# Sums written by the same matmuls as the weighted values, and the MLP as a third interleaved stream

## What was changed

The arrays `v1` and `v2` have 32 columns for each head: 16 of values and 16 that were zero. These are now one, so a head's matmul in `weigh` writes 16 rows of weighted values and 16 rows of sums; the matmuls of `sums` are gone. A strip of 32 partitions holds an even and an odd head; their results no longer add up in one place but stand in two halves of the bank. ScalarE copies the odd head's half with a 0/1 column as scale, VectorE adds the even head's half (values into `outT`, sums into `sumT`), takes the reciprocal, exchanges the 16 rows within each strip by a shuffle, and GpSimd multiplies.

The third normalisation and the MLP leave stream B and become stream C, with buffers and semaphores of their own. Stream C runs a turn later: a turn of the main loop now has C of pair i - 1, B of pair i and A of pair i + 1. There are two turns ahead of the loop (A; then B with A) and two behind it (C with B; then C). The order of the pieces within a turn and the table of banks are written anew on all engines, and waits that another wait implies are left out.

```diff
-CREDIT = ("hT", "h3_lo", "k1_done", "k2_done", "v1_done", "v2_done", "q_split", "nmax", "aug", "ex", "iv", "mu", "res",
-          "gelu", "y_stored", "xb", "xhat")
+CREDIT = ("h3_lo", "gelu", "res3")
...
-        PRE, MORE, LAST = range(3)
...
+        PRE0, PRE1, MORE, LAST1, LAST2 = range(5)
+        ALIVE = {PRE0: ("A",), PRE1: ("AB", "A"), MORE: ("ABC", "ABC"), LAST1: ("BC", "ABC"), LAST2: ("C", "BC", "ABC")}
...
+            def divide_out(i, u):
+                pool.wait_ge(S["turned"], at("turned", i, u + 1))
+                nc.gpsimd.tensor_tensor(outT[:, u % 2], outT[:, u % 2], sumT[:, u % 2], ALU.mult).then_inc(S["mu"], 1)
...
+            def odd_parts(i, u):
+                act.wait_ge(S["pv"], at("pv", i, u + 1))
+                if u >= 2:
+                    act.wait_ge(S["pr"], at("pr", i, u - 1))
+                nc.scalar.activation(sumT[:, u % 2], bank("pv", u)[:, D:2 * D], ACT.Copy, scale=halves[:, 0:1]) \
+                    .then_inc(S["odd"], 1)
+                nc.scalar.activation(outT[:, u % 2], bank("pv", u)[:, D:2 * D], ACT.Copy, scale=halves[:, 1:2]) \
+                    .then_inc(S["odd"], 1)
...
             def recips(i, u):
-                dve.wait_ge(S["sm"], at("sm", i, u + 1))
-
-                if u >= 2:
-                    dve.wait_ge(S["pr"], at("pr", i, u - 1))
-                nc.vector.reciprocal(recT[:, u % 2], bank("sm", u)[:, 0:D]).then_inc(S["iv"], 1)
-
-            def scale_out(i, u):
-                dve.wait_ge(S["pv"], at("pv", i, u + 1))
+                dve.wait_ge(S["odd"], at("odd", i, 2 * u + 2))
+                nc.vector.scalar_tensor_tensor(out=sumT[:, u % 2], in0=bank("pv", u)[:, 0:D], scalar=halves[:, 1:2],
+                                               in1=sumT[:, u % 2], op0=ALU.mult, op1=ALU.add).then_inc(S["merged"], 1)
+                nc.vector.scalar_tensor_tensor(out=outT[:, u % 2], in0=bank("pv", u)[:, 0:D], scalar=halves[:, 0:1],
+                                               in1=outT[:, u % 2], op0=ALU.mult, op1=ALU.add).then_inc(S["merged"], 1)
+                dve.wait_ge(S["merged"], at("merged", i, 2 * u + 1))
+                nc.vector.reciprocal(sumT[:, u % 2], sumT[:, u % 2]).then_inc(S["iv"], 1)
+            def turn_sums(i, u):
                 dve.wait_ge(S["iv"], at("iv", i, u + 1))
-                nc.vector.tensor_tensor(recT[:, u % 2], bank("pv", u)[:, 0:D], recT[:, u % 2], ALU.mult) \
-                    .then_inc(S["mu"], 1)
+                nc.vector.memset(wait_pad[:, 2:3], 0.0)
+                nc.vector.stream_shuffle(sumT[:, u % 2], sumT[:, u % 2], list(range(16, 32)) + list(range(16))) \
+                    .then_inc(S["turned"], 1)
...
                 b = u % 2
                 dve.wait_ge(S["pr"], at("pr", i, u + 1))
                 dve.wait_ge(S["xb"], at("xb", i, u + 1))
-                nc.vector.tensor_tensor(xres[:, b, :], bank("pr", u)[:, 0:D], xres[:, b, :], ALU.add) \
+                if u >= 2 and not is_first(i):
+                    dve.wait_ge(S["y_stored"], at("y_stored", i - 1, 32))
+                dst = xres3 if u >= 2 else xres
+                nc.vector.tensor_tensor(dst[:, b, :], bank("pr", u)[:, 0:D], xres[:, b, :], ALU.add) \
                     .then_inc(S["res"], 1)
 
-            def residual_last(i, b):
-                dve.wait_ge(S["pr"], at("pr", i, 5 + b))
-                dve.wait_ge(S["xb"], at("xb", i, 5 + b))
-                nc.vector.tensor_tensor(xres[:, b, :], bank("dn", b)[:, 0:D], xres[:, b, :], ALU.add) \
-                    .then_inc(S["res"], 1)
-
-            def gelu_high(i, n):
-                dve.wait_ge(S["gelu"], at("gelu", i, 2 * n + 2))
+            def residual_last(h, b):
+                dve.wait_ge(S["dn"], at("dn", h, 4 + b))
+                dve.wait_ge(S["xb3"], at("xb3", h, b + 1))
+                nc.vector.tensor_tensor(xres3[:, b, :], bank("dn", b)[:, 0:D], xres3[:, b, :], ALU.add) \
+                    .then_inc(S["res3"], 1)
...
-            nc.vector.memset(ones[:], 0.0).then_inc(S["folds_done"], 1)
             nc.vector.memset(nmax_t[:], 0.0)
-            nc.vector.memset(v1[:], 0.0)
-            nc.vector.memset(v2[:], 0.0)
+            nc.vector.memset(v1[:], 1.0)
+            nc.vector.memset(v2[:], 1.0)
...
-            def strips(dst, values, u):
-
-                for t in range(T1):
-                    for p in range(2):
-                        for s in range(4):
-                            m = nc.tensor.matmul(dst[STRIP * s:STRIP * s + STRIP, t * T:(t + 1) * T], values(8 * t + 2 * s + p),
-                                                 pts[:, s, 2 * t + p, :], start=(p == 0), stop=(p == 1))
-                return m
-
-            def sums(i, u, mode):
-
-                free("sm", u, mode)
-                pe.wait_ge(S["ex"], at("ex", i, 4 * u + 4))
-                strips(bank("sm", u), lambda h: ones[:, h % 2].rearrange("p q d -> p (q d)"), u).then_inc(S["sm"], 1)
-
             def weigh(i, u, mode):
...
                 v = v2 if att else v1
-                strips(bank("pv", u), lambda h: v[:, b, h, :], u).then_inc(S["pv"], 1)
+                for p in range(2):
+                    for t in range(T1):
+                        for s in range(4):
+                            m = nc.tensor.matmul(heads("pv", u)[STRIP * s:STRIP * s + STRIP, 2 * p + t, :],
+                                                 v[:, b, 8 * t + 2 * s + p, :], pts[:, s, 2 * t + p, :], start=True, stop=True)
+                m.then_inc(S["pv"], 1)
 
             def attended(i, u, mode):
-                free("pr", u, mode)
+                free("pr", u, mode, ("mu", u + 1))
                 pe.wait_ge(S["mu"], at("mu", i, u + 1))
                 for t in range(T1):
-                    m = nc.tensor.matmul(bank("pr", u)[:, 0:D], recT[:, u % 2, t * T:(t + 1) * T], wpo[:, u // 2, t, :],
+                    m = nc.tensor.matmul(bank("pr", u)[:, 0:D], outT[:, u % 2, t * T:(t + 1) * T], wpo[:, u // 2, t, :],
                                          start=(t == 0), stop=(t == T1 - 1))
                 m.then_inc(S["pr"], 1)
 
-            def up(i, n, mode):
-                free("up", n, mode)
-                pe.wait_ge(S["h3_lo"], at("h3_lo", i, 2))
...
+            def turn_x3(h, b, mode):
+                free("x3T", b, mode)
+                pe.wait_ge(S["xhat3"], at("xhat3", h, b + 1))
+                for k in range(KT):
+                    m = nc.tensor.transpose(bank("x3T", b)[:, k * T:(k + 1) * T], xhat3[:, b, k * P:(k + 1) * P], ident[:])
+                m.then_inc(S["x3T"], 1)
...
+                if "B" in ALIVE[mode][0]:
+                    scores(i, 0, mode)
+                if "C" in ALIVE[mode][0]:
+                    up(h, 0, mode)
+                    up(h, 1, mode)
+                    up(h, 2, mode)
+                if "B" in ALIVE[mode][0]:
+                    scores(i, 1, mode)
+                    turn_max(i, 0, mode)
+                if "C" in ALIVE[mode][0]:
+                    up(h, 3, mode)
+                    down(h, 0, mode)
+                    down(h, 1, mode)
+                if "B" in ALIVE[mode][0]:
+                    scores_turned(i, 0, mode)
                     values1(i, 0, mode)
-                    scores(i, 0, mode)
...
-            turn(None, 0, PRE)
-            with nc.Fori(0, TURNS - 1, engines=(pe.engine,), hint_back_edge=True) as i:
-                turn(i, i + 1, MORE)
-            turn(TURNS - 1, None, LAST)
+            turn(None, None, 0, PRE0)
+            turn(None, 0, 1, PRE1)
+            with nc.Fori(1, TURNS - 1, engines=(pe.engine,), hint_back_edge=True) as i:
+                turn(i - 1, i, i + 1, MORE)
+            turn(TURNS - 2, TURNS - 1, None, LAST1)
+            turn(TURNS - 1, None, None, LAST2)
```

More of the change, by code:

```diff
@@ new lines, in decoder_kernel @@
+        use("s", 0, 5, "nmax", 1, "B")
+        use("s", 1, 1, "nmax", 2, "B")
+        use("s", 2, 0, "nmax", 3, "B")
+        use("s", 3, 6, "nmax", 4, "B")
+        use("up", 0, 2, "gelu", 2, "C")
+        use("up", 1, 5, "gelu", 4, "C")
+        use("up", 2, 3, "gelu", 6, "C")
+        use("s", 4, 7, "nmax", 5, "B")
+        use("s", 5, 6, "nmax", 6, "B")
+        use("s", 6, 0, "nmax", 7, "B")
+        use("s", 7, 1, "nmax", 8, "B")
+        use("mT", 0, 5, "aug", 1, "B")
+        use("up", 3, 4, "gelu", 8, "C")
@@ new lines, in decoder_kernel @@
+        use("q0", 2, 4, "q0_done", 3, "A")
+        use("pt0", 0, 7, "pts0", 1, "A")
+        use("k0", 3, 0, "k0_done", 4, "A")
+        use("xT", 2, 2, "hT", 3, "B")
+        use("v0", 0, 4, "v0_done", 1, "A")
+        use("q2", 0, 7, "q_split", 3, "B")
+        use("q0", 3, 6, "q0_done", 4, "A")
+        use("pr", 1, 4, "res", 2, "B")
+        use("pt0", 1, 0, "pts0", 2, "A")
+        use("s", 8, 3, "nmax", 9, "B")
+        use("s", 9, 7, "nmax", 10, "B")
+        use("s", 10, 2, "nmax", 11, "B")
@@ new lines, in decoder_kernel @@
+        use("sT", 10, 5, "ex", 11, "B")
```

(127 more changed lines are left out.)

873 lines of the change are left out of this document (415 added, 458 removed).

## The computation

```python
# block 0: cross-attention, heads of 64
h = layernorm(x, gamma, beta)
Q, K, V = heads(h @ Wq), heads(context @ Wk), heads(context @ Wv)     # 16 heads of 64
attn = softmax(Q @ K.T, axis=-1) * 64 ** -0.5
x = x + (attn @ V) @ Wo + bo
# block 1: decoder block, heads of 16
h = layernorm(x, ln1_w, ln1_b)
q, k, v = heads(h @ qkv_w + qkv_b)
attn = softmax(masked(q @ k.T * 16 ** -0.5, causal and key padding), axis=-1)
x = x + (attn @ v) @ proj_w + proj_b
h = layernorm(x, ln2_w, ln2_b)
q, k, v = heads(h @ q_w + q_b), heads(enc @ k_w + k_b), heads(enc @ v_w + v_b)
attn = softmax(masked(q @ k.T * 16 ** -0.5, key padding), axis=-1)
x = x + (attn @ v) @ out_w + out_b
h = layernorm(x, ln3_w, ln3_b)
x = x + gelu(h @ mlp1_w + mlp1_b) @ mlp2_w + mlp2_b
```

## Where the time went without the edit

| | kernel before |
|---|---|
| profiled execution | 1454.04 us, span 1452.3 us |
| TensorE matmuls busy | 1346.7 us (93%) |
| TensorE weight loads busy | 1198.7 us (83%) |
| VectorE busy | 1008.5 us (69%) |
| ScalarE busy | 766.1 us (53%) |
| GpSimd busy | 312.7 us (22%) |
| chain that ended last | TensorE 89%, issue 3%, ScalarE 3%, VectorE 2% |
| mean granted TensorE clock | 0.989 |

### Its profile

How to read it: one execution, slowest core, us unless ns; L and a number is a source line. 1 busy time by engine, 2 the same in 40 slices (tenths; PEclk the granted TensorE clock), 3 DMA queues, 4 the chain that set the end, 5 groups by cost and what they waited for, 6 DMA issues and landing times.

```text
span 1452.3 us, 46703 instructions
## 1 busy us (share of the span) xinstructions
PE 1346.7 (93%) x18091; PEld 1198.7 (83%) x18107; DVE 1008.5 (69%) x2435; ACT 766.1 (53%) x1786; POOL 312.7 (22%) x426
## 2 busy tenths in 40 slices
PE   2689999999999999999999999999999999999966
PEld 1568898888889888888888888888888888888856
DVE  4436867676776868677686767768686777867664
ACT  3055556555564655556465555645565555546412
POOL 3021312212221221122122122212212221312200
PEclk9999999999999999999999999999999999999988
DMA  7100000000100000010000000010000001000000
GB/s 226 38 16 18 2 25 3 9 19 2 26 2 25 3 9 19 2 26 2 25 3 9 19 6 22 2 26 2 16 12 9 19 2 26 2 11 2 9 3 8
DMA packets 41686, 25.50 MB, mean 18 GB/s; under 512 B 24188, under 2 KB 40096, under 8 KB 41504
## 3 DMA queue, kind: packets, MB, share of 16 engines
q1 hardware_dynamic: 40896, 22.04, 5.6%
q0 software_dynamic: 608, 0.54, 0.1%
HBM read 18.38 MB, written 4.19 MB: 16 GB/s over the span
## 4 chain that ended last, share of the span: by engine, by line
PE 89%; issue 3%; ACT 3%; DVE 2%; POOL 1%; DMA 1%; SPq 0%; POOLq 0%; ACTq 0%; DVEq 0%
PE bank L1238 26%; PE bank L1475 9%; PE bank L1258 7%; PE bank L1378 6%; PE bank L1265 6%; PE bank L1318 5%; PE bank L1338 5%; PE bank L1465 5%; PE bank L1500 4%; PE bank L1437 4%; PE bank L1327 4%; PE bank L1401 2%; PE bank L1429 2%; PE bank L1679 1%; PE bank L1371 1%
## 5 line engine op out<-in xcount | busy, mean ns | idle before, releaser
L669 ACT ACTIVATE pts<-bank,key_add 128x512 f32<-128x512 f32 x256 | 156.8, 688 | 126.3 <-PE bank L1465 125.0
L522 POOL TENSOR_TENSOR rstd_t<-vare,minus_half 128x1 f32<-128x1 f32 x96 | 54.4, 566 | 733.8 <-DVE vare L804 733.6
L516 POOL TENSOR_TENSOR probs<-probs,rec 128x512 f32<-128x512 f32 x128 | 135.7, 1060 | 269.8 <-DVE rec L840 268.2
L907 DVE TENSOR_REDUCE nmax_t<-bank 128x4 f32<-128x512 f32 x256 | 163.0, 685 | 30.6 <-PE bank L1437 30.6
L624 ACT ACTIVATE probs<-bank,nmax_t 128x128 f32<-128x128 f32 x512 | 144.5, 383 | 17.6 <-DVE nmax_t L833 16.1
L632 ACT ACTIVATE pts_t<-bank 128x512 f32<-128x512 f32 x128 | 76.6, 598 | 111.6 <-PE bank L1327 111.6
L833 DVE TENSOR_REDUCE nmax_t<-bank 128x4 f32<-128x512 f32 x128 | 86.4, 687 | 56.2 <-PE bank L1318 56.2
L925 DVE RECIPROCAL recT<-bank 128x256 f32<-128x256 f32 x64 | 112.3, 1754 | 16.9 <-PE bank L1475 16.9
L898 DVE TENSOR_SCALAR q<-bank,halves_q,half_bias 128x128 f32<-128x128 f32 x256 | 87.4, 404 | 26.9 <-PE bank L1378 25.2
L838 DVE TENSOR_REDUCE sum<-probs 128x4 f32<-128x512 f32 x128 | 85.3, 666 | 14.0 <-ACT probs L624 13.7
L1318 PE MATMUL bank<-k,q 64*128 64x128 f32 x1024 | 74.1, 284 | 17.2 <-ACT pts L669 14.9
(11 more groups left out here) (207 smaller groups left out, 3972.2 us busy)
## 6 DMA issues: line engine op xcount, KB each, us to landing
x_in<-in_x_dram SPq DMA_DIRECT2D x16, 256.0 KB, 3.0
out_dram<-xres SPq DMA_DIRECT2D x32, 128.0 KB, 2.4
c_in<-in_ctx_dram SPq DMA_DIRECT2D x16, 192.0 KB, 3.3
stage<-in_L_xattn_mlp_w_dram SPq DMA_DIRECT2D x2, 1024.0 KB, 6.8
c_in<-in_ctx_dram SPq DMA_DIRECT2D x16, 64.0 KB, 2.2
stage<-in_L_xattn_Wq_dram SPq DMA_DIRECT2D x1, 1024.0 KB, 10.5
stage<-in_L_xattn_Wo_dram SPq DMA_DIRECT2D x8, 128.0 KB, 9.7
m_in<-in_mask_BxS_bf_dram SPq DMA_DIRECT2D x64, 16.0 KB, 5.9
```

The lines of the kernel that those rows point to most:

```text
L516: nc.gpsimd.tensor_tensor(probs0[:, g % 3], probs0[:, g % 3], rec0[:, g % 4, :].unsqueeze(2).to_broadcast([P, 4, T]), ALU.mult) \
L669: nc.scalar.activation(pts[:, s].rearrange("p h q -> p (h q)"), bank("sT", 4 * u + s)[:], ACT.Exp, bias=key_add[:, u // 2, u % 2:u % 2 + 1 ...
L907: nc.vector.tensor_reduce(nmax_t[:, :, s, :, 0], bank("s", 4 * u + s)[:].rearrange("p (t r k) -> p t r k", t=T1, r=2), AX, ALU.max, negate ...
```

## Forecast, written ahead of the run

The prediction took TensorE to bound the kernel and summed 1453.6 - 70 (matmuls with ones) - 5 (idle time) - 3 (end) to about 1376 us, range 1356 to 1398 us.

## Timing with the edit

Run time went down by 5.0%.

The changed kernel took 1381.63 us (median of four executions, 1380.32 to 1382.47), the kernel before 1453.93 us on the same chip: a ratio of 0.9503, 95% interval 0.9484 to 0.9521, so 72.3 us less.

A forecast was written before the change was run, and what follows sets the result against it.

The forecast's parts named there:

- TensorE bounds the kernel: Steady stretch, 700 to 1300 us: TensorE busy 584.8 of 600 us, so work taken from it comes back almost in full.
- 70 us for the removed matmuls: Matmuls multiplying exponentials by ones: their 70.0 us of TensorE time counted as saved, the 5.9 us of idle before them not.
- 5 us from idle time in the loop: Holding the MLP back one turn gives independent matmuls; of some 30 us TensorE idle in all, 5 us expected back.
- 3 us gained at the end: At the end, the previous pair's MLP fills part of TensorE's idle; last MLP alone, last attention's chains longer: 3 us counted.
- The path grows by about 3 us a unit, hidden: Path from values to projection, 64 units: grows by about 3 us each, behind other TensorE work.
- The strongest case for slower, waits before the projections (1472 us): In-order TensorE waits for half of the 3 us added to each of 64 paths: 96 us, about 1472 us; slower 0.03.
- the estimate of 500 to 700 ns: GpSimd multiply replacing one on VectorE: 0.5 to 0.7 us, half the 512-column multiply or somewhat more.

## Looking back

### Why the prediction was nearly right, and which of its terms were not

Forecast were 1376 us (1356 to 1398); measured were 1381.63 us. The main cause of the gain is the TensorE work that is no longer issued: the 1024 matmuls that multiplied exponentials by ones. Issuing as many matmuls of the same kind again in the changed kernel brought 70.2 us back (1451.82 us) and cancelled the gain. With the third stream and the new order kept and only the sums taken the old way the kernel took 1441.16 us: of the 72.3 us the new sums bring about 60, the stream and the order about 12. The gain needs an order that hides the longer path from values to projection: in the two orders of two streams that were tried the new sums made the kernel slower.

- **TensorE bounds the kernel: right.** TensorE was busy 584.8 of 600 us in the loop before and 592.79 of 600 us after. VectorE, ScalarE and GpSimd together got 147 us more work (55.8, 40.7 and 50.1 us), and the time still fell by 72.3 us.
- **70 us for the removed matmuls: read off the wrong number, and too large by 10 to 16 us where the ones were taken out.** The 70 us were the busy time of the group, and busy intervals of matmuls that follow each other overlap: matmuls with ones that were busy for 1.08 us were followed by the next ones after 0.89 us. Their own time (each from its start to the next one's start) was 3.70 us a turn, 59 us in 16 turns. Left out of the old kernel with nothing else changed but the source of the reciprocal, they gave 53.5 us. Taken out in the new order, with the longer path in exchange, they gave 59.5 us. Put in a second time in the changed kernel, they cost 70.2 us, of which 56 us were own time and 0.90 us a turn a wait that came with them. The Trainium skill, "Perfetto Trace Analysis", section "Identifying the Most-Contended Engine", says that the busy share of matmuls is "not a good measure of how close you are to roofline", since they are pipelined; the trace agrees that they overlap, with 0.89 against 1.08 us.
- **5 us from idle time in the loop: too small.** Idle TensorE time fell from 2.09 to 0.65 us a turn, 20 us over the 14 turns of the loop. Of the 1.44 us, 0.66 came with the third stream and the new order alone (1.43 us idle with the old sums kept). The other 0.77 us is a wait at a product of the first block that went with the ones and came back when as many matmuls were put in again (10.8 us in 11 waits). The profile names no releaser for it. It ended 1.3 to 1.6 us after a packet of instructions had landed each time, and the changed kernel loads 143 such packets where the other two load 159, so it is most likely a wait for code. With the 3.70 us of the ones and 0.5 us less own time of other matmuls, a turn became 5.5 us shorter, 77 us over the 14 turns.
- **3 us gained at the end: wrong in sign.** What follows the loop grew from 81.4 to 97.2 us. The third stream alone, with the old sums, made it 89.6 us, because the MLP of one more pair is left for the end. With the new sums it is 7.6 us more: TensorE waits 7.7 us for the longer path there, where with the old sums it waited 0.8 us at the same place. In exchange the first turn with the decoder block has no MLP and is 6.9 us shorter, with 3.2 us less ahead of it. Together these ends cost 5.7 us where 3 us of gain were expected. The granted clock in the stretch after the loop was 0.77 (0.85 before). As a mix of its two levels, 1.2 and 2.4 GHz, that is an estimated 46% of the stretch at the lower one (30% before).
- **The path grows by about 3 us a unit, hidden: right for the loop of the new order, and wrong for the old one.** At the end of the changed kernel the path from the last value matmul to the projection reads, from the chain that ended last (start us, us, what):

```profile
1349.72 1.97 PE bank L1576 x32
...
1351.71 0.47 ACT sumT L722
1352.18 0.38 ACT outT L724
...
1352.58 0.48 DVE sumT L998
1353.06 0.39 DVE outT L1000
1353.45 1.66 DVE sumT L1003
...
1355.18 0.43 DVE sumT L1009
...
1355.67 0.74 POOL outT L540
...
1356.55 2.06 PE bank L1584 x4
```

  and in the kernel before, from its timeline, where the reciprocal starts as soon as the matmuls with ones are done and runs beside those with values:

```profile
1426.56 1.08 PE L1475 MATMUL bank<-pts,ones 128*32 128x128 f32 x32 [1.53 <-ACT pts L669]
1427.43 1.08 PE L1475 MATMUL bank<-pts,v 128*32 128x128 f32 x32
1427.70 1.76 DVE L925 RECIPROCAL recT<-bank 128x256 f32<-128x256 f32 x1 [2.21 <-PE bank L1475]
1429.56 0.42 DVE L930 TENSOR_TENSOR recT<-bank,recT 128x256 f32<-128x256 f32 x1
...
1430.13 1.10 PE L1500 MATMUL bank<-wpo,recT 128*128 128x256 f32 x4 [1.62 <-DVE recT L930]
```

  From the end of the values' matmuls to the projection it is 1356.55 - 1351.69 = 4.9 us against 1430.13 - 1428.51 = 1.6 us, so 3.2 us were added, as forecast. In the new order TensorE waited for it three times, 7.7 us in all, each time after the loop. With the new sums put into the old order it waited 64 times, 164.9 us in all, the clock granted in the loop fell to 0.94, and the kernel took 1648.67 us.
- **The strongest case for slower, waits before the projections (1472 us): the mechanism is real, but in the new order it came to 7.7 us instead of 96.** With the new sums in the old order the kernel took 1648.67 us, and with the projections moved to later places among the first block's matmuls 1591.68 us.

That the sum came within 6 us is in part luck: the terms that were too large (the ones, the end) and the one that was too small (idle time) nearly cancelled. By own time, about 52 us of the 14 turns came from the ones (3.70 us a turn), 20 us from idle time and 6 us from other matmuls, 78 us together; the ends took 6 us back, and 72 us are left.

What stays open: what ends the wait that went with the ones, and whether an order of two streams can hide the longer path as well. The third stream was never taken out of the changed kernel with its order kept, as the MLP's matmuls stand there ahead of the results that they would need.

### What to carry to other kernels

Work that the bounding engine needn't do is to be priced by its time from start to next start beside the busy time of its group, and idle time can come and go with it: here 1024 matmuls of one kind had 70 us of busy time and 59 us of own time, and were worth 53.5 or 59.5 us where they were taken out and 70.2 us where they were put in. A change that shortens the busiest engine and lengthens a path beside it has to come with an order in which that engine has other work for the length of the path: here the new sums made the kernel 5% faster with such an order and 10 to 13% slower in the two orders without it. A stage put off by a turn took 1.1 us off each turn here and cost 8.2 us once, in a longer end.

### What the runs showed of the hardware that was not expected

- With the new sums in the old order TensorE waited 2.6 us on average before each projection, and slower matmuls followed: scores of 16 records took 1.16 us ahead of such a wait and 2.08 us behind it, with a granted clock of 0.94 over the loop. With the old path kept in the same order the clock was 1.00 and the waits for the projection 1.2 us in all. All matmuls but those of values took 79.2 us of own time a turn in the run with the waits (a turn of 96.21 us, less 12.35 us idle and 4.63 us of values), and 74.1 us without them.
- VectorE's normalisation took 585 ns on average after the change and 401 ns before, with the same shape. What decided was whether a GpSimd pass was running when it began. In the changed kernel 31 of the 64 began so and took 737 to 812 ns; the other 33 took 403 to 414 ns, also the 16 during which a GpSimd pass began. One of each kind, and the GpSimd passes beside them:

```profile
738.22 0.41 DVE L945 TENSOR_SCALAR h_f<-xres,mv,rstd_t 128x256 f32<-128x256 f32 x1
...
739.07 0.81 DVE L945 TENSOR_SCALAR h_f<-xres,mv,rstd_t 128x256 f32<-128x256 f32 x1 [0.44 <-POOL rstd_t L544]
```

```profile
738.38 0.65 POOL L544 TENSOR_TENSOR rstd_t<-vare,minus_half 128x1 f32<-128x1 f32 x1 [0.23 <-DVE vare L869]
739.00 1.46 POOL L557 TENSOR_TENSOR xres<-xres,brow 128x256 f32<-128x256 f32 x2
```

  The first normalisation began 0.16 us ahead of a GpSimd pass and kept its 0.41 us, while that pass took 0.65 us instead of 0.55 us. GpSimd began its two additions 0.07 us ahead of the second normalisation, which took twice as long. The Trainium skill, "SBUF — State Buffer", section "Who interferes with whom", says that VectorE and GpSimd share one pair of ports, and "Issue order, not op shape, decides who blocks"; the trace agrees, as whichever came second was the slower one. It was not free: all that TensorE still waits for in the middle of the loop, 0.65 us a turn, is the results of this pass (in the whole kernel 32 times):

```profile
PE bank L1465 <- DVE h_f L945: 14.2, 32, 3.0
```

  Of the 0.65 us, 0.37 stand right behind the slowed pass of each turn, which was 0.40 us late. Sixteen turns of 0.37 us, an estimated 6 us, are what another place for the GpSimd pass could bring; no run tested it.
- A ScalarE copy of 128x256 with a scale column took 490 ns, a copy of the same shape without one 383 ns, both from PSUM and in the changed kernel. The shuffle took 440 ns, and the GpSimd multiply of 128x256 735 ns, somewhat above the estimate of 500 to 700 ns.
